# Gated cross-attention and 4-bit FFN block: attention unrolled over the pairs, one PSUM ring of four banks, one score bank pair, and a dequantisation spread over three engines

**Profiler page.** How to read it: one execution, slowest core, us unless ns; L and a number is a source line. 1 busy time by engine, 2 the same in 40 slices (tenths; PEclk the granted TensorE clock), 3 DMA queues, 4 the chain that set the end, 5 groups by cost and what they waited for, 6 DMA issues and landing times.

```text
span 588.7 us, 9221 instructions
## 1 busy us (share of the span) xinstructions
PE 552.7 (94%) x3113; PEld 468.7 (80%) x3113; DVE 360.0 (61%) x701; ACT 264.1 (45%) x708; POOL 136.1 (23%) x199
## 2 busy tenths in 40 slices
PE   6979999999999999999999989989999999999997
PEld 5869987877977877987877878767788887888885
DVE  4587499856499866489967489986734432311112
ACT  3465575654465645365744456663523221111110
POOL 1000455420345520336520165630000000000000
PEclk8999999999999999999999999999999999999999
DMA  7956957713856621865630966652733200400001
GB/s 204 288 210 251 386 187 240 247 46 114 292 223 226 218 95 58 309 246 200 200 153 21 314 245 205 222 201 74 248 109 107 63 13 1 143 1 0 1 0 72
DMA packets 38489, 94.70 MB, mean 161 GB/s; under 512 B 4344, under 2 KB 14602, under 8 KB 36030
## 3 DMA queue, kind: packets, MB, share of 16 engines
q1 hardware_dynamic: 32120, 53.82, 27.8%
q10 hardware_dynamic: 2486, 23.60, 11.2%
q0 software_dynamic: 3856, 16.91, 8.3%
HBM read 75.32 MB, written 19.07 MB: 160 GB/s over the span
## 4 chain that ended last, share of the span: by engine, by line
PE 64%; DVE 18%; issue 6%; ACT 6%; DMA 4%; SPq 1%; DVEq 0%; ACTq 0%
PE ps_scores L981 19%; PE ps_ring L998 16%; PE ps_pt L1137 5%; PE ps_ring L1137 5%; PE ps_ring L1085 4%; PE ps_ring L1098 4%; PE ps_scores L1065 3%; DVE oT L855 2%; DVE negmax L841 2%; ACT probs L601 2%; DVE oT L856 2%; DVE pT L880 2%; DVE qT L708 2%; PE ps_pt L998 2%; DMA x1n<-x_scratch 1%
## 5 line engine op out<-in xcount | busy, mean ns | idle before, releaser
L981 PE MATMUL ps_scores<-x2T,wgu 128*128 128x512 f32 (+1 forms) x528 | 123.6, 390 | 0.3 <-issue 0.3
L981 PEld LDWEIGHTS ps_scores<-x2T,wgu 128*128 128x128 f32 (+1 forms) x528 | 97.8, 185 | 22.6 <-issue 0.7
L469 POOL TENSOR_SCALAR probs<-probs,rsums 128x256 f32<-128x256 f32 x128 | 60.7, 486 | 124.1 <-DVE rsums L846 124.0
L998 PE MATMUL ps_ring<-hT,wqT 128*128 128x256 f32 x540 | 72.9, 288 | 10.3 <-DVE oT L856 9.2
L998 PEld LDWEIGHTS ps_ring<-hT,wqT 128*128 128x128 f32 x540 | 67.1, 191 | 16.8 <-DVE oT L856 13.6
L1098 PE MATMUL ps_ring<-woT,oT 128*128 128x512 f32 x288 | 72.5, 396 | 3.5 <-DVE kT L707 1.3
L934 DVE TENSOR_TENSOR silu<-ps_scores,silu 128x512 f32<-128x512 f32 (+1 forms) x22 | 15.2, 690 | 98.1 <-PE ps_scores L981 98.1
L1098 PEld LDWEIGHTS ps_ring<-woT,oT 128*128 128x128 f32 x288 | 52.9, 188 | 17.7 <-DVE kT L707 2.0
L490 POOL TENSOR_TENSOR dq_q<-dq_q,dq_t 128x688 f32<-128x688 f32 (+2 forms) x27 | 40.5, 1499 | 104.8 <-DVE dq_q L773 104.8
L601 ACT ACTIVATE probs<-ps_scores,negmax 128x256 f32<-128x256 f32 x128 | 58.2, 468 | 6.2 <-DVE negmax L841 6.2
L590 ACT ACTIVATE oT<-ps_ring 32x128 fp32r<-32x128 f32 x96 | 25.6, 266 | 68.0 <-PE ps_ring L1085 67.3
(11 more groups left out here) (141 smaller groups left out, 890.3 us busy)
## 6 DMA issues: line engine op xcount, KB each, us to landing
woT<-wo_scratch ACTq DMA_DIRECT2D x15, 1536.0 KB, 7.4
wo_scratch<-woT SPq DMA_DIRECT2D x4, 1536.0 KB, 6.7
wgu_scratch<-dq_q SPq DMA_DIRECT2D x16, 344.0 KB
st_gu<-wgu_scratch SPq DMA_DIRECT2D x20, 256.0 KB, 3.4
wo_raw<-in_L_xattn_Wo_dram SPq DMA_DIRECT2D x1, 3072.0 KB, 22.2
dq_q<-_L_ffn_gate_qweight_dram SPq DMA_DIRECT2D x8, 344.0 KB, 4.1
dq_q<-in_L_ffn_up_qweight_dram SPq DMA_DIRECT2D x8, 344.0 KB, 3.8
dq_q<-_L_ffn_down_qweight_dram SPq DMA_DIRECT2D x10, 256.0 KB, 3.4
```

Of the source, the lines that this page charges most:

```text
L469: op = nc.gpsimd.tensor_scalar(probs[:, u % 2, h], probs[:, u % 2, h], rsums[:, u % 2, h:h + 1], 1.0, ALU.mult, ALU.mult)
L981: op = nc.tensor.matmul(ps_scores[0:w, at % 2, mat * 512:mat * 512 + 512], wgu[:, n, a, mat, c, 0:w], x2T[:, b, c, hf * 512:(hf + 1) * 512 ...
L998: op = nc.tensor.matmul(dst, stationary(a, c), moving(b, c), start=(c == 0 and n == 0), stop=(c == DC - 1 and n == len(PASSES) - 1))
```

**Starting point.**

- median of 3 runs: 592.8 us (591.02 to 593.17)
- the profiled execution: 590.56 us, span 588.7 us
- PE (TensorE) busy: 552.7 us, 94%
- DVE (VectorE) busy: 360.0 us, 61%
- ACT (ScalarE) busy: 264.1 us, 45%
- POOL (GpSimd) busy: 136.1 us, 23%
- instructions: 9221

**Reference program.**

```python
def _dequant(qweight, scales, qzeros, g_idx):
    w = (qw[:, None, :] >> shifts[None, :, None] & MAXQ).reshape(-1, qweight.shape[1])
    z = ((qz[:, :, None] >> shifts[None, None, :] & MAXQ) + 1).reshape(qzeros.shape[0], -1)
    s = scales[g_idx]
    return (w.astype(scales.dtype) - z[g_idx].astype(scales.dtype)) * s
...
def xattn(latents, context):          # Wq (1536, 512), Wk, Wv (384, 512), Wo (512, 1536)
    hidden = jnp.concatenate([context, latents], axis=1)
    q, k, v = latents @ Wq.T, hidden @ Wk.T, hidden @ Wv.T     # heads of 96, 4 query heads per key head
    scores = jnp.einsum('bkgqd,bksd->bkgqs', q, k) * scale
    attn = jax.nn.softmax(scores, axis=-1)
    return jnp.einsum('bkgqs,bksd->bkgqd', attn, v) ... @ Wo.T
def ffn(x):                           # 512 -> 1376 -> 512
    return (jax.nn.silu(xf @ Wg) * (xf @ Wu)) @ Wd
x = x + jnp.tanh(g_xattn[0]) * xattn(_layernorm(x), ctx_4096)
x = x + jnp.tanh(g_ffn[0]) * ffn(_layernorm(x))
```

**Modification.** The loop over the first three pairs becomes straight code. One ring of four PSUM banks now runs through prologue and pairs alike; the scores have one buffer of two banks in place of two, so that each score product waits for the exponentials of the unit before it. The transposes of the feed-forward input (X) go through the ring too, and gate and up products alternate between the score banks and two ring banks. In the dequantisation VectorE still unpacks, ScalarE then converts the block to float, and GpSimd subtracts the zero point and multiplies by the scale; before, VectorE converted and subtracted in one instruction. The zero points are stored with their 1 added. The first loads are reordered, the gates' loads move from ScalarE's queue to SyncE's, the step lists are rewritten, the feed-forward buffers are laid out so that their loads can begin before attention ends, and the last layer norm moves behind the first gate and up products.

```diff
 PAIR_STEPS = """
-    V0 V1 R1 V2 V3
-    P0 Q2.0 S2 D0 O0 E2 R2 Q2.1
-    P1 Q2.2 S3 D1 O1 E3 Y0 R3 L
-    P2 Q3.0 Q3.1 S4 D2 O2 E4 Y1 R4 A
+    V0 V1 R1 V2 V3 L
+    P0 Q2.0 S2 D0 O0 A E2 R2 Q2.1
+    P1 Q2.2 S3 D1 O1 E3 Y0 R3
+    P2 Q3.0 Q3.1 S4 D2 O2 E4 Y1 R4
     P3 Q3.2 H0 S5 D3 O3 E5 Y2 R5
     P4 H1 H2 S6 H3 D4 O4 E6 Y3 R6
...
 PRO_STEPS = """
-    k0 k1 k2 H0 H1 H2 H3 K0 q0 K1 q1 K2 q2 Q0.0 v0 Q0.1 v1 Q0.2 v2 z q3 q4 Z q5
-    q7 Q1.0 q8 q6 q9 q10 q11 o6 o7 o10 o8 o9 o11 Q1.1 S8 Q1.2 S9 o0 o1 o2 o3 o4 o5 E8 R8 E9""".split()
+    k0 H0 H1 H2 H3 k1 K0 k2 K1 q0 K2 q1 Q0.0 q2 Q0.1 v0 Q0.2 v1 v2 q3 q4 q5 Q1.0
+    q6 q7 Q1.1 q8 q9 q10 q11 o6 o7 o8 o9 o10 o11 Q1.2 z S8 E8 R8 o0 o1 o2 Z S9 o3 o4 o5 E9""".split()
...
+RING = 4
...
-        return self.jobs.index(job) % self.depth
+        return self.at(job) % RING
...
-        ps_scores = top.enter_context(nc.psum_tensor("ps_scores", [P, 2, GROUP * 256], F32))
+        ps_scores = top.enter_context(nc.psum_tensor("ps_scores", [P, GROUP * 256], F32))
         ps_pt = top.enter_context(nc.psum_tensor("ps_pt", [P, 2, 512], F32))
-        ps_ring = top.enter_context(nc.psum_tensor("ps_ring", [P, 2, 512], F32))
+        ps_ring = top.enter_context(nc.psum_tensor("ps_ring", [P, RING, 512], F32))
...
-            sp.dma_start(xin[:, 0:2, :], in_rows(x, 0)).then_inc(x_in, 16)
-
-            for j in range(QT):
+            def load_wk(j):
                 sp.dma_start(wk_raw[0:HD, j], Wk[j * HD:(j + 1) * HD]).then_inc(wk_in[j], 16)
                 sp.dma_start(wk_raw[HD:P, j], Wk[QT * HD + j * TAIL:QT * HD + (j + 1) * TAIL]).then_inc(wk_in[j], 16)
+
+            for m in range(2):
+                sp.dma_start(xin[:, m], x[m]).then_inc(x_first[m], 16)
+            load_wk(0)
             sp.dma_start(xin[:, 2:4, :], in_rows(ctx, 0)).then_inc(ctx_in, 16)
+            load_wk(1)
+            load_wk(2)
...
-                pool.wait_ge(unpacked, i * BLOCKS_PER_PAIR + (k + 1))
-                w = dq_q[0:rows, k % 2, 0:width].bitcast(F32)
+                n = i * BLOCKS_PER_PAIR + (k + 1)
...
+                pool.wait_ge(floated, n)
+                q = dq_q[0:rows, k % 2, 0:width]
+                w = q.bitcast(F32)
+                nc.gpsimd.tensor_tensor(out=w, in0=w, in1=dq_t[0:rows, k % 2, width:2 * width],
+                                        op=ALU.subtract).then_inc(dq_chain, 1)
+                pool.wait_ge(dq_chain, n)
                 nc.gpsimd.tensor_tensor(out=w, in0=w, in1=dq_t[0:rows, k % 2, 0:width], op=ALU.mult).then_inc(w_ready, 1)
...
-            with act.Fori(0, PAIRS - 1, 1) as i:
+            for i in range(PAIRS - 1):
                 body(i, False)
...
+            def float_block(i, last, k):
+                name, cb, t, rows = dequant_blocks(i, last)[k]
+                q = dq_q[0:rows, k % 2, 0:NB if name != "down" else D]
+                act.wait_ge(unpacked, i * BLOCKS_PER_PAIR + (k + 1))
+                nc.scalar.activation(q.bitcast(F32), q, ACT.Copy).then_inc(floated, 1)
...
+                    if not (steps is PRO_STEPS and b == 0):
+                        pe.wait_ge(expd, i * UNITS + u)
...
-                            op = nc.tensor.matmul(ps_scores[:, b, h * 256:(h + 1) * 256], stat, mov, start=(n == 0),
+                            op = nc.tensor.matmul(ps_scores[:, h * 256:(h + 1) * 256], stat, mov, start=(n == 0),
```

More of the change, by code:

```diff
@@ L81 @@
 LAST_STEPS = """
-    V0 V1 N0 R1 V2 N1 V3
+    V0 V1 R1 V2 V3
     P0 Q2.0 S2 D0 O0 E2 R2 Q2.1
[L84 to L89, removed]
+    P1 Q2.2 S3 D1 O1 E3 Y0 R3 N0
+    P2 Q3.0 Q3.1 S4 D2 O2 E4 Y1 R4 T0
+    P3 Q3.2 S5 D3 O3 E5 Y2 R5 N1
+    P4 S6 D4 O4 E6 Y3 R6 T1 N2
+    P5 S7 O5 E7 R7 Y4 X0 X1 D5 T2
+    P6 W0 X2 X3 O6 Y5 P7 G W1 O7 Y6 U X4 X5 Y7""".split()
 EARLY = 6
@@ L92, with steps_of, split_jobs, __init__ @@
 W_EARLY = 2
-def pair_steps(last):
-    return LAST_STEPS if last else PAIR_STEPS
+def steps_of(i):
+    return PRO_STEPS if i < 0 else LAST_STEPS if i == PAIRS - 1 else PAIR_STEPS
 def ring_jobs(steps):
[L100 to L107, removed]
-class Ring:
[L113 to L120, removed]
+    return [s for s in steps if s[0] in "VQHKOYXkvqo"]
+def split_jobs(steps):
+    return [s for s in ring_jobs(steps) if s[0] != "Y"]
+ATT_JOBS = sum(len(ring_jobs(steps_of(i))) for i in range(-1, PAIRS))
+ATT_SPLIT = sum(len(split_jobs(steps_of(i))) for i in range(-1, PAIRS))
+RING = 4
+class Ring:
+    def __init__(self, i):
+        self.jobs, self.split = ring_jobs(steps_of(i)), split_jobs(steps_of(i))
+        self.first = sum(len(ring_jobs(steps_of(k))) for k in range(-1, i))
+        self.first_split = sum(len(split_jobs(steps_of(k))) for k in range(-1, i))
+    def at(self, job):
+        return self.first + self.jobs.index(job)
     def bank(self, job):
-        return self.jobs.index(job) % self.depth
+        return self.at(job) % RING
     def done(self, job):
-        return self.first + (self.jobs.index(job) + 1)
+        return self.at(job) + 1
     def slot(self, job):
[L131 to L135, removed]
+        return max(self.at(job) + 1 - RING, 0)
     def high(self, job):
         return self.first_split + (self.split.index(job) + 1)
+def last_on(banks):
+    return max(n + 1 for n in range(ATT_JOBS) if n % RING in banks)
 def dequant_blocks(i, last):
@@ L239, in build @@
         ffn = ExitStack()
-        wgu = sbuf(ffn, "wgu", [P, NT, 2, 2, DC, P], F32R)
+        wgu_tiles = [sbuf(ffn, f"wgu{n}", [P, 2, 2, DC, P], F32R) for n in range(7)]
+        res_b = sbuf(ffn, "res_b", [P, 2, D])
+        hidden = sbuf(ffn, "hidden", [P, 2, 2, 512], F32R)
+        silu = sbuf(ffn, "silu", [P, 2, 512])
+        st_d = sbuf(ffn, "st_d", [P, 2, D])
+        wgu_tiles.append(sbuf(ffn, "wgu7", [P, 2, 2, DC, P], F32R))
+        res_a = sbuf(ffn, "res_a", [P, 2, D])
         st_gu = sbuf(ffn, "st_gu", [P, 2, 2, DC, P])
@@ L244, in build @@
         wd = sbuf(ffn, "wd", [P, NT, 2, D], F32R)
[L245 to L248, removed]
+        wgu_tiles += [sbuf(ffn, f"wgu{n}", [P, 2, 2, DC, P], F32R) for n in range(8, NT)]
+        res = [res_a[:, 0], res_a[:, 1], res_b[:, 0], res_b[:, 1]]
         ffn.close()
@@ L287, in build, with ring_bank, gate_up_bank, x_done @@
         block = top.enter_context(nc.Block())
+        def ring_bank(n):
+            return ps_ring[:, n]
+        def gate_up_bank(at, mat):
+            return ps_ring[:, mat] if at % 2 else ps_scores[:, mat * 512:mat * 512 + 512]
+        tail_ring = Ring(PAIRS - 1)
+        def x_done(m):
+            return tail_ring.done(f"X{m}") if m < EARLY else ATT_JOBS + (m - EARLY + 1)
+        def x_high_done(m):
+            return tail_ring.high(f"X{m}") if m < EARLY else ATT_SPLIT + (m - EARLY + 1)
         def x_bank(m):
-            return ps_scores[:, int(m in (4, 5)), m % 2 * 512:m % 2 * 512 + 512]
-        def ring_bank(n):
-            return ps_ring[:, n] if n < 2 else ps_pt[:, n - 2]
+            return ps_ring[:, tail_ring.bank(f"X{m}") if m < EARLY else m - EARLY + 2]
         def in_rows(src, i):
@@ L332, in _ @@
             sp.dma_start(table_d[:, 0, :], down[1]).then_inc(table_out, 16)
-            sp.wait_ge(z_chain, 2)
+            store_wo(2, wo_stored[0])
+            store_wo(3, wo_stored[1])
+            sp.wait_ge(z_chain, 3)
             zeros = dq_t[:, 1]
@@ L380, in body @@
             def body(i, last):
-                ring = Ring(i, pair_steps(last))
+                ring = Ring(i)
                 blocks = len(dequant_blocks(i, last))
@@ L400, in body @@
                 if last:
+                    sp.wait_ge(w_out, 16 * (BLOCKS_PER_PAIR * PAIRS - 1))
+                    sp.wait_ge(ring_full, ring.done("Q3.2"))
+                    load_d(0)
+                    load_d(1)
                     load_gu(2)
@@ L410, in body @@
                     sp.dma_start(xres[:], in_rows(x, i + 1)).then_inc(xres_in, 16)
-            with sp.Fori(0, PAIRS - 1, 1) as i:
+            for i in range(PAIRS - 1):
                 body(i, False)
             body(PAIRS - 1, True)
[L417 to L420, removed]
             def load_res(hf):
-                sp.dma_start(res[:], x1_scratch[hf * 4:hf * 4 + 4].rearrange("m p d -> p m d")).then_inc(res_in, 16)
+                for k, half in enumerate((res_a, res_b)):
+                    rows = x1_scratch[hf * 4 + 2 * k:hf * 4 + 2 * k + 2]
+                    sp.dma_start(half[:], rows.rearrange("m p d -> p m d")).then_inc(res_in, 16)
             sp.wait_ge(x1_out, PAIRS * 32)
@@ L513, in body @@
                 gather(i, last, 0)
-                follow(i, last, pair_steps(last))
+                follow(i, last, steps_of(i))
                 if not last:
@@ L518, in _ @@
             follow(-1, False, PRO_STEPS)
-            with pool.Fori(0, PAIRS - 1, 1) as i:
+            for i in range(PAIRS - 1):
                 body(i, False)
@@ L605, in follow @@
                 for step in steps:
-                    if step in ring.split:
```

(74 more changed lines are left out.)

83 lines of the change are left out of this document (37 added, 46 removed).

**Outcome.** Slower: a run takes 4.0% more time than it did.

The kernel after the change took 615.76 us in the median of four runs (613.14 to 616.91), against 592.29 us before (four runs now; 592.8 was the median of the first three): a ratio of 1.040, with a 95% interval of 1.0375 to 1.0425. It is slower by 4%, where 585 us had been forecast. The profiled execution took 613.14 us, its span is 611.0 us, and the mean granted clock of TensorE fell from 0.997 to 0.966 of full speed.

What follows compares the result with a forecast made beforehand. TensorE was taken as the bound, busy 552.7 of 588.7 us. Ring banks 7, loads 1, small work and unrolled loops 3, less 3 for score waits, gave 8 us: 592.8 to about 585 us, 8 in 10 between 575 and 592.

Steps and rivals of the forecast that it cites:

- The price of the conversion: Pairs: ScalarE's 0.75 us pass against 1.0 us to spare; waits of 0 to 1 us at two units per pair, 3 us lost.
- The rival that came true: ScalarE's queue: conversion ahead of output evacuation delays every exponential, 1 us at each of 32 units, about 614 us; slower 0.13.
- The gain from four ring banks: Projections waiting for the attention-output evacuation on VectorE: four banks remove about 7 of 9.2 us.
- The prologue's gain: Prologue and loop boundaries: reordered loads give about half of the 2.1 us Wk wait, small work and unrolled loops perhaps 3 us.

Runs made afterwards that it cites:

- E3: Not a run: a step of the kernel's step list, the exponentials on ScalarE, standing after the block and output steps; it has no measured time of its own.

**Why the prediction was wrong.**

The main cause of the slower time is the conversion to float that was given to ScalarE. With only this conversion moved to VectorE, as a copy, the kernel took 592.96 instead of 615.76 us; 592.29 us were measured before the change. With the whole dequantisation put back it took 590.39 us.

- **The price of the conversion** was the step that failed. The prediction took 0.75 us for it, set this against 1.0 us to spare, and expected waits of 0 to 1 us for the exponentials at two units of each pair, 3 us in all. There were 9 such waits, so their number was about right, but they took 14.7 us in all and up to 2.5 us each. The pass did take 0.78 us, but its length is not its price. In ScalarE's queue it stands ahead of the output evacuation and the exponentials (the step list has D1 O1 E3: block, output, exponentials), and its input comes from VectorE, which first takes the maxima and then unpacks. In a unit of the third pair the value products ended at 261.6 us, and the evacuation, which reads them, began at 263.8: 1.4 us went to the wait for the unpacking and 0.78 to the pass. Without the conversion the evacuation (1.33 us) runs beside the maxima, and the exponentials start 0.39 us after these; with it they started 2.55 us after. Since the one score buffer is free only after the exponentials, TensorE waited 14.7 us for them, against 1.0 us with the dequantisation put back. The delay also went another way, through VectorE, which takes its half of each output after ScalarE: it waited 58.4 us for ScalarE there, against 11.2 us before the change, and 16.9 with the conversion moved to VectorE. The Trainium skill, page "PSUM — Partial Sum Buffer", section "Engine vs sequencer instructions", states that the queues of ScalarE, VectorE and GpSimd are strictly first in, first out; the trace agrees, as the evacuation stood those 2.2 us behind the conversion.

- **The rival that came true** was named: this chain, at 1 us for each of 32 units, 614 us in all. The prediction gave it too small a chance, since it read the order of the queue as evacuation first. That 614 is so near to 615.76 is in part luck: TensorE waited for the exponentials 9 times and not 32, and much of the loss is longer matmul time.

- **The slow clock** was not in the sum at all. After waits of 1.66 and 1.08 us six value products took 2.58 us, where the six before them took 1.60. The mean granted clock fell from 0.997 to 0.966; in the run with the dequantisation put back it was 0.980. Between the spans of that run and of the kernel after the change lie 22.8 us: TensorE was idle for 12.2 us more, and busy for 10.6 us more (558.7 for 548.1) with as many matmuls.

- **That the place in the queue is the whole of it** is not shown. With the conversion put behind the exponentials, and GpSimd's passes behind its normalisation, the waits for the exponentials fell to 1.0 us, yet the kernel took 615.82 us: VectorE then stood 31 us for raw blocks of weights, which come into two buffers only. A pass on a third engine lengthens the block's round; ahead of the exponentials it delays these, behind them it delays the next block. Which of the two moved engines made the round too long was not tried apart. Nor was a second score buffer put back beside the conversion. The single buffer by itself is cheap here: without the conversion on ScalarE it cost TensorE 1.0 to 1.5 us of waits in three runs.

- **The gain from four ring banks** was right in kind: of the 9.2 us of waits behind the output evacuation 7 were to go, and that row is gone. How much time this gave was not measured apart. With the dequantisation put back the second and third pair took 84.1 and 85.3 us, against 90.4 and 90.3 before, 11 us less. With the old orders put back as well they took 88.9 and 86.0, in an execution 4 us above that run's median, so that up to half of the 11 us goes with the new orders and not with the ring and the straight code.

- **The prologue's gain** came out near the forecast: 4 us for the loads, the small work and the loop's ends together, and the prologue shortened by 3.1 us, from 59.7 to 56.5. In the other traces with this prologue list it took 55.6 to 57.8 us, so that the gain is 2 to 4 us. What the loads, and what the moved table work, have of it was not measured apart.

- **Losses that were not foreseen** are the orders. The first pair has a hole of 7.2 us: with the table work late in the prologue the last store of Wo lands at 72 us, and the layer norm stands ahead of the transposed probabilities while its input lands at 73.5 us. The last pair took 88.0 us for 78.1; with its old list alone it kept 88.2, and why it is so long was not settled. The feed-forward stage has one wait of 3.9 us for its last transposes; it was gone when these went through the score banks again and the last layer norm came before them. Beside the conversion, putting back the last pair's list or the layer norm gave nothing (614.47 and 615.93 us), and the layer norm with the tables 3 us (612.72). With the dequantisation back as well, all of them together gave 6 us: 584.38 against 590.39 us, a ratio of 0.985 to the kernel before the change. That this is the predicted 585 us is luck: the forecast was for the whole change, with 3 us for the conversion and nothing for the orders.

**What to carry to other kernels.**

A short pass given to a half-idle engine costs what it keeps waiting behind it in that engine's queue, not its own length: look up when its input is ready, and what stands behind it in that queue and in the queue of the engine that works after it. Before a second buffer is given up, add the whole chain that frees the remaining one, in queue order, and count a work item's round through its own buffers too. Where the waits of TensorE grow, look at its granted clock as well; here it fell from 0.997 to 0.966. And undo the largest cause first: beside it, the last pair's list, the layer norm, and the layer norm with the tables showed 0, 0 and 3 us when they were put back, and all orders together 6 us once it was gone.

**What the runs showed of the hardware.**

The conversion of a 128x688 block of int32 to float took 0.78 us on ScalarE and 0.52 us as a copy on VectorE, so that the engine with more time to spare was also the slower one for it. GpSimd's second pass over the same block took 1.66 us, as its first; without it, and with VectorE's conversion and subtraction in one instruction again, the time moved by only 2.6 us of the 25.

TensorE's granted clock fell after short waits. In the third pair after the change it was 1.00 over a score product and 0.56 over the value products behind it:

```profile
267.00:268.70 1.70, 1.70 (x12) 1.50 (x12) 1.66 (x5) 1.69 (x4) 0.66 (x2) 1.00 0.30 123
269.80:272.30 2.50, 2.50 (x7) 1.73 (x8) 2.46 (x5) 0.00 (x0) 1.46 (x2) 0.56 0.44 138
```

Before the fall the engine had had three waits in that pair, of 1.44, 1.66 and 1.08 us, with matmuls between them; six value products took 2.58 us after the last and 1.60 after the first. After the hole of 7.2 us in the first pair they took 2.84 us, at a granted clock of 0.51 (76 to 79 us). The Trainium skill, page "TensorE: Matmul & The Clock Gate", section "Part 1: The HAM clock gate (the "warmup" mystery)", states two levels, 1.2 and 2.4 GHz; the 0.51 there and the 1.00 above agree with that.
